# Rows picked by TensorE: two more tiles' worth of places, and the picks one step ahead

## The diff under test

Two places are picked by TensorE in all tiles of the first batch (tile 0 too) and in tiles 10 to 15 of each later one, for which the rows of h are loaded into val once per batch. The picks of tile v + 2 stand at the end of step v, where those of tile v + 1 stood in its middle; the one-hots move in the same way, and ScalarE's copy of tile v + 1 comes early in step v. The load of the next batch's x rows (xn) is issued one step earlier.

```diff
@@ def picks(g):
-            return 2 if 1 <= g < TILES else 0
+            return 2 if g < TILES or g % TILES >= 10 else 0
@@ SyncE, step
-                if n:
-                    m = (b + 1) * PAIRS + t - N_FIRST
-
-                    sp.wait_ge(hn_stored[u], (b + 1) * 64 + (t - N_FIRST) // 2 * 16)
-                    load_xn(m, xn[u][:, :, :], xn_in[u])
...
+                if n_next:
+
+                    sp.wait_ge(hn_stored[1 - u], (b + 1) * 64 + (t + 1 - N_FIRST) // 2 * 16)
+                    load_xn((b + 1) * PAIRS + t + 1 - N_FIRST, xn[1 - u][:, :, :], xn_in[1 - u])
@@ ScalarE, step
                     nc.scalar.copy(hcat[:, :, :], ps_t[:, :].rearrange("p (k n) -> p k n", n=P)).then_inc(S["cat_ready"], 1)
+                if v < LAST and picks(v + 1):
+                    copy_picks(v + 1)
...
-                if v < LAST and picks(v + 1) > 1:
-                    copy_picks(v + 1)
@@ VectorE, step
-                    if v < LAST:
-                        for k in range(picks(v + 1)):
-                            one_hot(v + 1, k)
                     dve.wait_ge(S["out0_done"], v + 1)
...
                 if new and not sweep:
                     item_leaky(o, it, 0)
+                if v + 2 <= LAST:
+                    one_hots(v + 2)
@@ TensorE
-                    ins = T.matmul(spread_keys[i], top2[g % 2][:, k:k + 1].to_broadcast([P, P]), ident, start=True, stop=True)
+                    ins = T.matmul(spread_keys[i], top2[:, k:k + 1].to_broadcast([P, P]), ident, start=True, stop=True)
...
             def step(b, i, u, t, a, l, old):
                 v = b * TILES + i * 2 + u
                 it = (b - 1) * 32 + i * 4 + u * 2
-                spread(v + 1)
...
                 if a:
-                    transpose_signs(v + 4, 0)
-                if picks(v + 1) > 0:
-                    pick(v + 1, 0)
-                if a:
-                    transpose_signs(v + 4, 1)
+                    transpose_signs(v + 4)
                 if l:
                     pe.wait_ge(S["y1_ready"], v + 1)
                     for k in range(2):
                         ins = T.transpose(ps_t[:, k * P:(k + 1) * P], y1[:, k * P:(k + 1) * P], ident)
                     ins.then_inc(S["y1_transposed"], 1)
-                if picks(v + 1) > 1:
-                    pick(v + 1, 1)
                 if a:
                     make_words(v + 4)
...
                     ins.then_inc(S["h_done"], 1)
+                if v + 2 <= LAST:
+                    spread(v + 2)
                 if old:
                     av(it - 1, 1)
                     if t % 8 == 0:
                         close_sweep()
+                if v + 2 <= LAST:
+                    pick(v + 2)
```

More of the change, by code:

```diff
@@ L127, in graph_layers @@
         cand2 = sb("cand2", [P, KEEP, WORD], fp32)
-        top2 = [sb(f"top2_{u}", [P, 32], fp32) for u in range(2)]
+        top2 = sb("top2", [P, 32], fp32)
         place = sb("place", [P, TILES], fp32)
@@ L344, in load_p, with step @@
                 sp.dma_start(lk[jj][:, 0:HALF], p_rest[i % 32 - 16]).then_inc(p_in[jj], 16)
-            def step(b, tb, t, n, a, l, e, w, last, new, old):
+            def step(b, tb, t, n, n_next, a, l, e, w, last, new, old):
                 v = b * TILES + t
@@ L412, in step @@
                         sp.wait_ge(S["cat_transposed"], b * TILES)
-                    store_hn(1 - tb, t - N_FIRST, m, u, xn[u][:, :, :])
+                    store_hn(1 - tb, t - N_FIRST, (b + 1) * PAIRS + t - N_FIRST, u, xn[u][:, :, :])
                 if t % 4 == 3 and l and not (last and t == 15):
@@ L431, in round_ @@
                 for t in range(TILES):
-                    step(b, tb, t, n=0 <= t - N_FIRST < PAIRS and not last, a=not (last and t >= 10),
+                    step(b, tb, t, n=0 <= t - N_FIRST < PAIRS and not last,
+                         n_next=0 <= t + 1 - N_FIRST < PAIRS and not last, a=not (last and t >= 10),
                          l=True, e=(t == 15 and not last) or (not first and t < 7),
@@ L672, in step @@
                     evacuate_signs(v + 4, (v + 4) % 8 * P, 1)
-                if v < LAST and picks(v + 1) == 1:
-                    copy_picks(v + 1)
                 if rest:
@@ L760, in last_batch @@
                                          ).then_inc(bank_gelu, 1)
+            if picks(0):
+                copy_picks(0)
             round_(0, first=True)
@@ L854, in search @@
                     dve.wait_ge(order, nn)
-                    nn = o.mark(V.max(top2[u][:, 0:8], nodes))
+                    nn = o.mark(V.max(top2[:, 0:8], nodes))
                 for r in range(1, 4):
@@ L861, in search @@
                         dve.wait_ge(order, nn)
-                        nn = o.mark(V.match_replace(work, top2[u][:, 8 * r - 8:8 * r], nodes if r == 1 else work, 0.0))
+                        nn = o.mark(V.match_replace(work, top2[:, 8 * r - 8:8 * r], nodes if r == 1 else work, 0.0))
                     if find_words and r < 3:
@@ L870, in search @@
                         dve.wait_ge(order, nn)
-                        nn = o.mark(V.max(top2[u][:, 8 * r:8 * r + 8], work))
+                        nn = o.mark(V.max(top2[:, 8 * r:8 * r + 8], work))
                 if find_words:
@@ L878, in search @@
                     dve.wait_ge(order, nn)
-                    V.tensor_scalar(idx[u][:, :], top2[u][:, 0:KEEP], -1.0, float(N), ALU.mult, ALU.add
+                    V.tensor_scalar(idx[u][:, :], top2[:, 0:KEEP], -1.0, float(N), ALU.mult, ALU.add
                                     ).then_inc(S["idx_ready"], 1)
@@ L892, in chunk_max, with one_hots @@
                 V.tensor_reduce(dst, gb[c][:, :, :].rearrange("p k c -> p c k"), AX.X, ALU.max).then_inc(maxed[c], 1)
[L895 to L902, removed]
+            def one_hots(g):
+                for i in range(picks(g)):
+                    dve.wait_ge(S["keys_spread"], picked_before(g + 1))
+                    dve.wait_ge(S["picked"], picked_before(g))
+                    V.tensor_tensor(onehot[i].rearrange("p (m n) -> p m n", n=P),
+                                    spread_keys[i].unsqueeze(1).to_broadcast([P, TILES, P]),
+                                    place[:, :].unsqueeze(2).to_broadcast([P, TILES, P]), ALU.is_equal
+                                    ).then_inc(S["onehot_ready"], 1)
             o = Order(order)
@@ L932, in _ @@
             read_words(o, 1)
+            one_hots(0)
             search(o, 1, 0, True, False)
@@ L936, in _ @@
             chunk_max(o, 0, 0)
+            one_hots(1)
             end_order(o)
@@ L1228, in _, with transpose_signs @@
             T = nc.tensor
-            def transpose_signs(a, half):
+            def transpose_signs(a):
                 pe.wait_ge(S["signed"], a + 1)
                 pe.wait_ge(S["words_read"], a)
[L1233 to L1237, removed]
+                for half in range(2):
+                    pe.wait_ge(S["edges_ready"], 2 * a + half)
+                    for m in range(PAIRS):
+                        ins = T.transpose(sgt[:, m * P:(m + 1) * P],
+                                          sg[:, (half * PAIRS + m) * P:(half * PAIRS + m + 1) * P], identb)
+                    ins.then_inc(S["signs_transposed"], 1)
             def spread(g):
@@ L1246, in spread, with pick @@
                         pe.wait_ge(S["leaky_ready"], g // TILES * TILES)
-                    ins = T.matmul(spread_keys[i], top2[g % 2][:, k:k + 1].to_broadcast([P, P]), ident, start=True, stop=True)
+                    ins = T.matmul(spread_keys[i], top2[:, k:k + 1].to_broadcast([P, P]), ident, start=True, stop=True)
                     if i == picks(g) - 1:
                         ins.then_inc(S["keys_spread"], 1)
-            def pick(g, i):
+            def pick(g):
                 b = g // TILES
[L1254 to L1263, removed]
+                for i in range(picks(g)):
+                    pe.wait_ge(S["onehot_ready"], picks_before(g) + i + 1)
+                    if b:
+                        pe.wait_ge(S["rows_in"], 32 * b)
+                    else:
+                        pe.wait_ge(S["hn_ready"], PAIRS)
+                    pe.wait_ge(S["picks_copied"], picked_before(g))
+                    for m in range(TILES):
+                        ins = T.matmul(picked_rows[i], onehot[i][:, m * P:(m + 1) * P], rows_of(b, m), start=m == 0, stop=m == TILES - 1)
+                    if i == picks(g) - 1:
+                        ins.then_inc(S["picked"], 1)
             def make_words(a):
@@ L1429, in _ @@
             pe.wait_ge(S["zeros_ready"], 1)
+            pe.wait_ge(S["consts_in"], 16 * 3)
             for a in range(4):
-                transpose_signs(a, 0)
-                transpose_signs(a, 1)
+                transpose_signs(a)
+                if a == 2:
+                    spread(0)
                 make_words(a)
-            pe.wait_ge(S["consts_in"], 16 * 3)
+                if a == 2:
+                    pick(0)
```

(2 more changed lines are left out.)

## What the kernel has to compute

```python
h = relu(layernorm(x))
scores = where(adj != 0, -arange(N), -inf)
vals, idx = top_k(scores, 25)                  # the first 25 neighbours of each node
feats = where(valid, h[idx], -inf)             # 25 rows of h per node
agg = feats.max(over the 25)                   # (and max with 0 if degree <= 25)
x = x + relu(concat([h, agg]) @ W0 + b0)       # layer 0
h = relu(layernorm(x)) @ W1                    # layer 1
e = leaky_relu(s1[:, None] + s2[None, :], 0.4) # s1, s2: h times the halves of a
att = softmax(where(adj > 0, e, -1e20), over rows)
x = x + gelu(att @ h)
```

## Baseline

| | |
|---|---|
| time, median of 3 | 4224.18 us |
| profiled execution | 4237.53 us, span 4235.6 us |
| TensorE busy (matmul) | 2843.2 us, 67% |
| VectorE busy | 3413.7 us, 81% |
| ScalarE busy | 2018.3 us, 48% |
| GpSimd busy | 3053.6 us, 72%, 3166 gathers of 963 ns |
| mean granted clock of TensorE | 0.757 |

### One profiled run, no edit

How to read it: one execution, slowest core, us unless ns; L and a number is a source line. 1 busy time by engine, 2 the same in 40 slices (tenths; PEclk the granted TensorE clock), 3 DMA queues, 4 the chain that set the end, 5 groups by cost and what they waited for, 6 DMA issues and landing times. The chain is left out here.

```text
span 4235.6 us, 46406 instructions
## 1 busy us (share of the span) xinstructions
PE 2843.2 (67%) x14588; PEld 2155.5 (51%) x14588; DVE 3413.7 (81%) x7244; ACT 2018.3 (48%) x2719; POOL 3053.6 (72%) x3176
## 2 busy tenths in 40 slices
PE   4878846666666666666666666667666666666679
PEld 3666634444444454445544444445444445444458
DVE  6878789966998669986799767997689966898666
ACT  4323356533665236653366424663356632665236
POOL 5776677777777777777777777777777777777740
PEclk9988867777777777777777777767777777777779
DMA  6554566666666666666666666666666666666641
GB/s 221 162 177 151 168 192 212 215 219 221 198 214 212 222 215 205 214 226 223 203 213 205 227 220 199 213 206 223 224 210 214 215 219 209 215 221 194 188 154 49
DMA packets 411355, 856.34 MB, mean 202 GB/s; under 512 B 66851, under 2 KB 247974, under 8 KB 394726
## 3 DMA queue, kind: packets, MB, share of 16 engines
q0 software_dynamic: 152160, 415.70, 31.7%
q1 hardware_dynamic: 258950, 437.67, 30.6%
HBM read 710.50 MB, written 142.61 MB: 201 GB/s over the span
## 5 line engine op out<-in xcount | busy, mean ns | idle before, releaser
L498 POOL DMA_INDIRECT gb<-h_table,idx x3166 | 3048.7, 963 | 1033.6 <-issue 954.6
L1285 PE MATMUL ps_av<-hz,lk 128*128 128x256 f32 x3584 | 1070.1, 464 | 85.9 <-DVE hz L985 85.8
L892 DVE TENSOR_REDUCE hl<-gb 128x256 f32<-128x3328 f32 x127 | 734.8, 5786 | 342.6 <-DMA gb<-h_table,idx 304.0
L1285 PEld LDWEIGHTS ps_av<-hz,lk 128*128 128x128 f32 x3584 | 843.3, 242 | 306.2 <-issue 154.9
L892 DVE TENSOR_REDUCE gb<-gb 128x256 f32<-128x3328 f32 x128 | 748.4, 5847 | 4.8 <-DMA gb<-h_table,idx 4.8
L1354 PE MATMUL ps_l<-w,hcat 128*128 128x256 f32 x1016 | 455.2, 626 | 85.7 <-ACT hcat L654 85.7
L1350 PE MATMUL ps_l<-cf,hl 128*128 128x128 f32 x508 | 112.0, 361 | 573.6 <-issue 493.1
L654 ACT COPY hcat<-ps_l 128x512 f32<-128x512 f32 x127 | 74.5, 586 | 741.6 <-PE ps_l L1350 741.6
L515 ACT ACTIVATE sg<-ps_c 128x1024 bf16<-128x1024 bf16 x256 | 260.2, 1017 | 331.5 <-PE ps_c L1235 320.9
L1354 PEld LDWEIGHTS ps_l<-w,hcat 128*128 128x128 f32 x1016 | 309.5, 319 | 193.2 <-ACT hcat L654 128.5
L1350 PEld LDWEIGHTS ps_l<-cf,hl 128*128 128x128 f32 x508 | 73.0, 180 | 618.6 <-issue 618.6
(11 more groups left out here) (181 smaller groups left out, 4002.2 us busy)
## 6 DMA issues: line engine op xcount, KB each, us to landing
ad<-in_adj SPq DMA_DIRECT2D x128, 1024.0 KB
p_rest<-lk SPq DMA_DIRECT2D x112, 512.0 KB, 3.5
lk<-p_rest SPq DMA_DIRECT2D x112, 512.0 KB, 4.2
gb<-h_table,idx POOLq DMA_INDIRECT x3166
edges_t<-stage SPq DMA_DIRECT2D x32, 1024.0 KB
edges<-edges_t SPq DMA_DIRECT2D x64, 512.0 KB, 6.6
xl<-in_x SPq DMA_DIRECT2D x128, 128.0 KB
hl<-h_table SPq DMA_DIRECT2D x128, 128.0 KB
```

The lines of the kernel that those rows point to most:

```text
L498: pool.indirect_dma_start(gb[c][:, s + (c > 0), :], None, table[tb], bass.IndirectOffsetOnAxis(idx[u][:, k:k + 1], 0)).then_inc(gathered[c ...
L892: V.tensor_reduce(dst, gb[c][:, :, :].rearrange("p k c -> p c k"), AX.X, ALU.max).then_inc(maxed[c], 1)
L1285: ins = T.matmul(ps_av[:, k * C:(k + 1) * C], lk[jj][:, k * P:(k + 1) * P], hz[jj][:, :], start=False, stop=False)
```

## A guess before measuring

It took TensorE's in-order step, with the picks at its end behind the wait for y, to replace GpSimd's gathers as the bound: 4224 + 175 (later batches) + 64 (first batch) = 4463 us, predicted as 4460, range 4350 to 4570.

## Timing with the edit

The kernel now needs 10.1% more time.

The changed kernel takes 4649.1 us (median of 4 runs, 4641.93 to 4659.73) against 4221.27 us (4217.15 to 4225.51) for the kernel before on the same chip: ratio 1.1015, 95% interval 1.099 to 1.1041, some 428 us more. The forecast was 4460 us, in a range up to 4570: the right side, and not much more than half of the loss.

A forecast was written before the change was run, and what follows sets the result against it.

The forecast's parts named there:

- the end of TensorE's in-order step puts the picks on the path: TensorE's step: picks moved to its end no longer fill the wait for y; two add 14.2 us.
- 35.4 against 31.4, 16 times, 64 us: First batch: y after 13 us, chunk maximum 5.9, one-hot 2.3, picks 14.2 make 35.4 us a step; 64 us lost.
- as forecast (13): First batch's step: y comes after 13 us, before VectorE's chunk maximum, one one-hot and the picks.
- 36.3, or 5 more than 31.3, times 42, less some 5 per batch: Later batches' 42 tiles with added picks: 36.3 us each against 31.3, 210 us, or 175 after GpSimd's lead.
- the sum of 38.5: Later step on TensorE: second ps_av product starts 20 us after transposes, takes 4.3, then 14.2 of picks: 38.5 us.
- a warmer clock: TensorE in later steps: a warmer clock may give back 2 or 3 us of 38.5; 36.3 was taken.
- The lead that GpSimd gains: Later batches: GpSimd's gained lead gives back some 5 us per batch, 210 us becoming 175.
- The earlier load of xn earns little: Load of xn: issued earlier, it shortens a wait beside the path and earns little; no size given.
- The rival, that a warm TensorE fits its work into the pace of 23 gathers at 4120 us: Whole kernel: warm TensorE keeps GpSimd's pace, 86 gathers stay saved, 4120 us; chance of faster by over 0.2%: 0.09.

## Afterwards

### Why the prediction had the side right and the size wrong

**The main cause is the order, not the work.** In the changed kernel the picks and their one-hots stand at the end of the step, one tile ahead. There they close a loop: transposes of hl, output, search, y, last products, spread, one-hots (in later batches the second product into ps_av in their place), two picks, next transposes. It takes 37.5 us, where a later step took some 31.3 us before, the pace of its 25 gathers, and a step of the first batch 30.5 us on average. With the order of TensorE's picks, spread and one-hots put back, and the same picks, loads and early load of xn kept, the kernel took 4183.49 us against 4649.1: the order costs 466 us, more than the whole loss, and the rest of the change together gains about 1% (ratio 0.9897).

**That the end of TensorE's in-order step puts the picks on the path: right.** With each pick halved to eight products a pick step fell from 37.5 to about 30.5 us and the kernel to 4261.77 us: the steps lost all, or nearly all, of the 5.8 to 8.6 us that their picks gave up.

**But the picks' place on TensorE was only half of the order.** The prediction gave TensorE's step as the cause; VectorE stood in its sum for the first batch only as a chunk maximum and a one-hot between y and the picks. With TensorE's picks put back in the middle and the one-hots left a step ahead the kernel still took 4622.55 us: VectorE takes the one-hots ahead of the chunk maximum that gives hl, and waits 6.32 us for their spread. It took both moves back. The one-hots were not moved alone, since the picks at the end of the step need them there, so the two shares stay open.

**The first batch, "35.4 against 31.4, 16 times, 64 us": undersized.** It measured 577.0 against 488.3 us, 89 more. Some 14 of the missing 25 us lie in the kernel before, whose steps in this batch took 30.5 us on average and not 31.4. The other 11 are the changed step: fourteen pick steps of 37.1 us on average and two without picks, 57 us together, against sixteen of 35.4. A step of 37.5 us has y at 12.5 us as forecast (13), but the one-hot did not follow the chunk maximum at once: it waited 1.94 us for the spread, which stands behind words and last products, and the first pick behind that idle time took 8.87 us, not 7.1. The work put ahead of the steps for tiles 0 and 1 was left out of the sum: the first copy of hl's transposes comes 19 us later. With the later picks taken out, the kernel lost 115 us (4333.19 against 4218.2), nearly all of it in these two places.

**The later batches, "36.3, or 5 more than 31.3, times 42, less some 5 per batch": the term that failed most.** It was 175 us; the seven batches lost 318. The path over TensorE was as forecast, y, the second product into ps_av, the picks, but most of its steps take 37.2 to 37.5 us in place of 36.3, about 1 us under the sum of 38.5 where 2.2 were allowed for a warmer clock. The greater miss is the first pick step of each batch. It was taken as one like the others, but before it was a short step, mostly 28.2 to 28.5 us, and then became 46.6 to 49.5, so that it costs 18 to 21 us and not 5: over seven batches some 100 us of the missing 143. Of those, about 6 per batch are the rows' load, which the forecast did not price: without it the kernel took 4606.89 us, 42 less (52 by the ratios to the runs beside them), and the step 40.3 to 42.2. The rest is the loop's own length in a step that had been short; in one of these, without the load, the eight output products took 3.78 us and not 1.99. The lead that GpSimd gains was given back as foreseen, about 6 us net in the last two steps of a batch.

**"The earlier load of xn earns little": right for the changed kernel as far as the traces tell, and not beyond it.** The chain above does not pass through it. In the old order it does: with the picks added to the kernel before, VectorE waited up to 9.2 us a time for xn, 216.5 us in all, most steps with picks took 32 to 37 us and the kernel 4354.08. The kernel with the order put back, which has the early load, has no such wait, steps of 29.3 us, and takes 171 us less. It differs from the other in tile 0's picks and the single top2 as well; that the early load makes up the difference was argued from the traces, and no run changed it alone.

**The rival, that a warm TensorE fits its work into the pace of 23 gathers at 4120 us: wrong for this order, right for the other.** The work does fit: with the order put back TensorE is busy 97 of 100 us in steps with picks, and these take 29.3 us. The price of the rival was too low by some 64 us. Its steps 8 and 9 of a batch, the load of the rows and the first picks, together take 65.5 to 69.3 us against 59.4 to 63.2 before, some 45 us over seven batches.

### What to carry to other kernels

Work that goes one step ahead is only off the path if nothing that the loop waits for stands behind it on its engine: follow each in-order engine round the loop, and put the early work into a wait that the loop already has. When a filler moves, move its producer's place too, or the loop closes through the other engine; here TensorE's part alone still left 35 us and more, both together gave 29.3. Price the first step of a stretch by itself, with the loads it starts and the length that this very step had before.

### What the runs showed of the hardware that was not expected

TensorE's work is not a fixed sum. Three steps with picks of a later batch, 519 matmuls in the records each time, in the changed kernel and then in the one with the order put back (stretch, length, busy us and count by engine, mean granted clock, DMA share, GB/s):

```profile
1051.90:1163.60 111.70, 94.52 (x519) 78.94 (x519) 74.94 (x133) 29.10 (x48) 65.66 (x70) 0.86 0.55 177
```

```profile
1380.10:1467.90 87.80, 84.86 (x519) 72.18 (x519) 76.11 (x137) 29.77 (x49) 60.66 (x66) 1.00 0.69 223
```

So the same instructions keep TensorE busy 31.5 us a step at a granted clock of 0.86, and 28.3 us at 1.00 in the other order; over the two kernels it is 3346.5 against 3207.1 us for 17512 matmuls. In later steps without picks, before, it was busy 65.7 of 100 us at 0.75, or 20.6 us in a step of 31.3; two picks of 7.1 us would make that 34.8, an estimate some 6 us above what the well placed picks gave. The eight matmul passes of the output took 3.78 us in the kernel before, in a step whose transposes came behind 5.05 us of idle time, and 1.99 us in the changed one, right behind the picks:

```profile
1391.27 1.09 PE L1350 MATMUL ps_l<-cf,hl 128*128 128x128 f32 x4 [5.05 <-issue]
...
1393.03 3.78 PE L1354 MATMUL ps_l<-w,hcat 128*128 128x256 f32 x8 [0.68 <-ACT hcat L654]
```

```profile
387.84 1.99 PE L1357 MATMUL ps_l<-w,hcat 128*128 128x256 f32 x8 [0.67 <-ACT hcat L654]
```

The Trainium skill, "TensorE: Matmul & The Clock Gate", section "What's actually happening", says that the throttled state is the default and activity releases it, between 1.2 and 2.4 GHz; these rows agree, with a ratio of 1.9. So a wait costs twice: itself, and the slower work behind it, as with the pick that took 9.64 us behind a wait for the rows and 7.19 without.
